# Mixture of experts on TensorE: 64-row products placed on both halves of the array, bias added in the activation, first weight copies held back

## What was changed

The fifth weight tile becomes 64 rows high and half as wide: blocks 0, 2, 4 of its output columns lie in partitions 0 to 63, blocks 1, 3, 5 in partitions 64 to 127. It is copied for every slot to `own_half`. The four full products of two blocks are issued first, then the two 64-row products, one on each half of the array's rows. The bias of the first product leaves the matmul and becomes the per-partition `bias` operand of ScalarE's activation, so that each activation covers one block instead of two; its values are copied once per slot from `bfc`. The wait for `xb` moves behind the first eight matmuls. The first copies of a narrow slot's first-product weights wait until the rows of slots 0 and 1 are transposed (`xs_t`).

```diff
-        xb = [sb(f"xb{u}", [66, WIDE], f16) for u in range(2)]
+        xb = [sb(f"xb{u}", [128, WIDE], f16) for u in range(2)]
+        bfc = sb("bfc", [128, E, HB])
...
-                            nc.vector.scalar_tensor_tensor(w_up[4][0:64, e, :], fcs[w][0:64, HID:2 * HID], WSCALE,
-                                                           w_up[1][0:64, e, :], ALU.mult, ALU.subtract).then_inc(fs_lo, 1)
+                            full = fcs[w][0:64, HID:2 * HID].rearrange("p (j s n) -> p s j n", s=2, n=128)
+                            high = w_up[1][0:64, e, :].rearrange("p (j s n) -> p s j n", s=2, n=128)
+                            for s in range(2):
+                                last = nc.vector.scalar_tensor_tensor(
+                                    w_up[4][64 * s:64 * s + 64, e, 0:HID // 2].rearrange("p (j n) -> p j n", n=128),
+                                    full[:, s, :, :], WSCALE, high[:, s, :, :], ALU.mult, ALU.subtract)
+                            last.then_inc(fs_lo, 1)
...
             def _(sp):
...
+                def half_in(p):
+                    e = expert(p)
+                    if p >= 2:
+                        sp.wait_ge(fc_done, ONE + NP * (p - 1))
+                    sp.dma_start(own_half[p % 2][:, :], w_up[4][:, ds(e, 1), 0:HID // 2].rearrange("p e n -> p (e n)"))\
+                        .then_inc(half_ld[p % 2], 16)
+
+                def first_in(p, former):
+                    e = expert(p)
+                    if former is not None:
+                        sp.wait_ge(fc_done, ONE + NP * (former + 1))
+                    else:
+                        sp.wait_ge(xs_t, ONE + 2)
+                    for k in range(4):
+                        sp.dma_start(own_up[k][:, :], w_up[k][:, ds(e, 1), :].rearrange("p e n -> p (e n)")).then_inc(up_ld, 16)
...
+                half_in(0)
+                half_in(1)
+                first_in(narrow[0], None)
+                second_in(narrow[0], None)
+                after = dict(zip(narrow, narrow[1:]))
+                for p in range(2, SL):
+                    half_in(p)
+                    if p - 2 in after:
+                        first_in(after[p - 2], p - 2)
+                    if p - 3 in after:
+                        second_in(after[p - 3], p - 3)
...
                 def up(s, e):
                     u = s % 2
                     pe.wait_ge(xs_in, ONE + s + 1)
-                    pe.wait_ge(xb_in, ONE + s + 1)
...
-                    for m in range(HB):
-                        for k in range(5):
-                            n = width(s)
-                            x = xb[u][:, 0:n] if k == 4 else xs[u][:, (k % 3) * n:(k % 3 + 1) * n]
-                            last = nc.tensor.matmul(ps[:, NP * u + m // 2, (m % 2) * n:(m % 2 + 1) * n],
-                                                    w[k][:, m * 128:(m + 1) * 128], x, start=(k == 0), stop=(k == 4))
-                        if m % 2:
-                            last.then_inc(fc_done, 1)
+                    n = width(s)
+                    place = [ps[:, NP * u + m // 2, (m % 2) * n:(m % 2 + 1) * n] for m in range(HB)]
+                    for pair in ((0, 5), (2, 1), (3, 4)):
+                        for m in pair:
+                            for k in range(4):
+                                nc.tensor.matmul(place[m], w[k][:, m * 128:(m + 1) * 128],
+                                                 xs[u][:, (k % 3) * n:(k % 3 + 1) * n], start=(k == 0), stop=False,
+                                                 skip_group_check=True)
+                        if pair[0] == 0:
+                            pe.wait_ge(xb_in, ONE + s + 1)
+                            pe.wait_ge(half_ld[u], 16 * (s // 2 + 1))
+                        else:
+                            pe.wait_ge(alone, 3 * s + (2 if pair[0] == 2 else 3))
+                        for m in pair:
+                            rows = slice(64 * (m % 2), 64 * (m % 2) + 64)
+                            x = xb[u][rows, 0:n] if m % 2 else xs[u][rows, n:2 * n]
+                            last = nc.tensor.matmul(place[m], own_half[u][rows, m // 2 * 128:(m // 2 + 1) * 128], x,
+                                                    start=False, stop=True, skip_group_check=True)
+                            last.then_inc(fc_done if m in (1, 3, 4) else alone, 1)
...
+                def bias_of(s):
+
+                    e = act.value_load(owner[ORDER[s]:ORDER[s] + 1, 0:1], min_val=0, max_val=E - 1)
+                    if s >= 2:
+                        act.wait_ge(hw_done, ONE + NP * (s - 1))
+                    nc.scalar.activation(own_bfc[s % 2][:, :], bfc[:, ds(e, 1), :].rearrange("p e m -> p (e m)"), ACT.Copy)\
+                        .then_inc(own_in, 1)
...
-                        nc.scalar.activation(hw[u][:, i, 0:2 * width(s)], ps[:, NP * u + i, 0:2 * width(s)], ACT.Gelu_apprx_tanh,
-                                             scale=1.0 / WSCALE).then_inc(hw_done, 1)
+                        for a in range(2):
+                            last = nc.scalar.activation(hw[u][:, i, a * n:(a + 1) * n], ps[:, NP * u + i, a * n:(a + 1) * n],
+                                                        ACT.Gelu_apprx_tanh, bias=own_bfc[u][:, 2 * i + a:2 * i + a + 1],
+                                                        scale=1.0 / WSCALE)
+                        last.then_inc(hw_done, 1)
                     if s + 2 < SL:
                         bias_rows(s + 2)
+                        bias_of(s + 2)
```

More of the change, by code:

```diff
@@ L54, with program @@
 ORDER = [0, 1, 2, 3, 16, 4, 5, 17, 6, 7, 18, 8, 9, 19, 10, 11, 20, 12, 13, 21, 14, 15, 22]
-def program(nc, x, consts, wqkvb, wo, gate, wfc, bias, wproj, out):
+def program(nc, x, consts, wqkvb, wo, gate, wfc, bias, bias_fc, wproj, out):
     f32, f16 = mybir.dt.float32, mybir.dt.float16
@@ L88, in program @@
         d_x = dram("d_x", (TP, NT, 2 * C), f16)
-        d_b = dram("d_b", (2, E * (HID + C)), f16)
+        d_b = dram("d_b", (2, E * C), f16)
         cst = sb("cst", [128, CW])
@@ L129, in program @@
         gts = sb("gts", [HC + 1, 2, E])
-        bq = sb("bq", [64, E * (HID + C) // 64])
-        bqh = sb("bqh", [64, E * (HID + C) // 64], f16)
-        bql = sb("bql", [64, E * (HID + C) // 64], f16)
+        bq = sb("bq", [64, E * C // 64])
+        bqh = sb("bqh", [64, E * C // 64], f16)
+        bql = sb("bql", [64, E * C // 64], f16)
         tri = sb("tri", [128, TP], f16)
@@ L787, in _ @@
                             sp.dma_start(bq[:, :], bias).then_inc(s_gt, 16)
+                            sp.dma_start(bfc[:, :, :].rearrange("p e m -> p (e m)"), bias_fc).then_inc(s_gt, 16)
                         if c + 3 < NC:
@@ L832, in chain @@
                         pool.wait_ge(g_prep, done[0])
-                    pool.wait_ge(s_gt, 32)
+                    pool.wait_ge(s_gt, 48)
                     chain(nc.gpsimd.tensor_copy(gth[:, :, :], gts[:, :, :]))
@@ L844, in _ @@
                     chain(nc.gpsimd.tensor_copy(ident16[:, :], ident))
-                    for u in range(2):
-                        chain(nc.gpsimd.memset(xb[u][64:66, :], 1.0))
                 @block.vector
@@ L1241, in _ @@
                 for k, part in enumerate((bqh, bql)):
[L1242 to L1245, removed]
+                    sp.dma_start(d_b[k:k + 1, :].rearrange("a (q n) -> (a q) n", q=64), part[:, :]).then_inc(s_bp, 16)
                 with sp.Fori(0, B // 2) as r:
@@ L1251, in _ @@
                             .then_inc(st_x[u], 16)
[L1252 to L1255, removed]
+                sp.wait_ge(s_bp, ONE + 32)
+                sp.dma_start(bpw[:, :, :].rearrange("p e n -> p (e n)"), d_b[:, :]).then_inc(s_bp, 16)
+                sp.wait_ge(s_bp, ONE + 48)
                 for u in range(4):
@@ L1489, in program @@
         early_g = sb("early_g", [1, 1])
-        own_up = [sb(f"own_up{k}", [128, HID], f16) for k in range(5)]
+        own_up = [sb(f"own_up{k}", [128, HID], f16) for k in range(4)]
+        own_half = [sb(f"own_half{u}", [128, HID // 2], f16) for u in range(2)]
+        own_bfc = [sb(f"own_bfc{u}", [128, HB]) for u in range(2)]
         own_ph = sb("own_ph", [128, HB * C], f16)
@@ L1498, in program @@
         rw_ld = [ctx.enter_context(nc.semaphore(f"rw_ld{u}")) for u in range(RB)]
-        up_ld, down_ld = (ctx.enter_context(nc.semaphore(n)) for n in ("up_ld", "down_ld"))
+        up_ld, down_ld, own_in, alone = (ctx.enter_context(nc.semaphore(n)) for n in ("up_ld", "down_ld", "own_in", "alone"))
+        half_ld = [ctx.enter_context(nc.semaphore(f"half_ld{u}")) for u in range(2)]
         s_ysc = [ctx.enter_context(nc.semaphore(f"s_ysc{u}")) for u in range(YB)]
@@ L1505, in _, with expert @@
             def _(sp):
[L1506 to L1509, removed]
-                    for k in range(5):
[L1511 to L1517, removed]
+                def expert(p):
```

(46 more changed lines are left out.)

## What the kernel has to compute

```python
def _L0_ffn_ref(x, gate_w, gate_b, w_fc, b_fc, w_proj, b_proj):
    ...
    scores = xf @ gate_w.T + gate_b
    top_s, top_i = jax.lax.top_k(scores, TOP_K)          # TOP_K = 2, E = 8
    gates = jax.nn.softmax(top_s, axis=-1)
    ...
    for j in range(E):
        h = jax.nn.gelu(xf @ w_fc[j].T + b_fc[j], approximate=True)   # 192 -> 768
        y = h @ w_proj[j].T + b_proj[j]                                # 768 -> 192
        out = out + comb[:, j:j + 1] * y
```

## The kernel as it stood

| | before |
|---|---|
| median of 3 runs | 473.39 us (468.39 to 473.91) |
| time of the profiled execution | 475.64 us |
| its span | 473.9 us |
| TensorE busy (matmul) | 353.7 us, 75% |
| VectorE busy | 282.4 us, 60% |
| ScalarE busy | 190.3 us, 40% |
| GpSimd busy | 251.6 us, 53% |
| matmuls | 8080 |
| TensorE busy, 320 to 440 us of the span | 19.5 to 20.0 of each 20 us |
| ScalarE busy, 320 to 440 us of the span | 4.8 to 5.7 of each 20 us |
| GpSimd busy, 340 to 440 us of the span | 13.7 to 15.1 of each 20 us |
| granted TensorE clock, 300 to 316 / 318 to 460 us | 0.50 / 1.00 |

### Profiler output for the unedited kernel

How to read it: one execution, slowest core, us unless ns; L and a number is a source line. 1 busy time by engine, 2 the same in 40 slices (tenths; PEclk the granted TensorE clock), 3 DMA queues, 4 the chain that set the end, 5 groups by cost and what they waited for, 6 DMA issues and landing times. The chain is left out here.

```text
span 473.9 us, 19838 instructions
## 1 busy us (share of the span) xinstructions
PE 353.7 (75%) x8080; PEld 284.2 (60%) x8080; DVE 282.4 (60%) x627; ACT 190.3 (40%) x436; POOL 251.6 (53%) x309
## 2 busy tenths in 40 slices
PE   0568878786368789999983650289999999999960
PEld 0346555554246667777762540269988988888850
DVE  2636576688504447777765579634766666566450
ACT  3446575544222547777754540123231322322300
POOL 1342222789499963555550530434877766778351
PEclk9958797855555769999985555569999999999995
DMA  5013224325596227888740240331455565556431
GB/s 206 10 50 106 100 100 150 117 101 174 122 240 204 75 76 231 251 247 244 218 153 1 71 169 33 96 106 19 97 140 127 120 153 140 115 118 178 88 36 16
DMA packets 45544, 59.20 MB, mean 125 GB/s; under 512 B 13567, under 2 KB 39709, under 8 KB 45231
## 3 DMA queue, kind: packets, MB, share of 16 engines
q1 hardware_dynamic: 34609, 36.61, 24.3%
q0 software_dynamic: 10288, 20.06, 19.2%
q10 hardware_dynamic: 592, 1.77, 1.2%
HBM read 30.05 MB, written 16.45 MB: 98 GB/s over the span
## 5 line engine op out<-in xcount | busy, mean ns | idle before, releaser
L1689 POOL DMA_INDIRECT out<-yo,give x39 | 65.2, 1673 | 46.7 <-DMA out<-yo,give 24.9
L1549 PE MATMUL ps<-xs,w_up 128*128 128x256 f16 x384 | 57.9, 280 | 2.4 <-ACT hw L1619 1.7
L1673 POOL DMA_INDIRECT row<-d_x,take x39 | 39.7, 1019 | 36.1 <-POOLq L1236 24.5
L1608 ACT ACTIVATE xb<-xs 64x256 f16<-64x256 f16 (+1 forms) x23 | 8.8, 384 | 105.7 <-DVE xs L1630 105.7
L1549 PEld LDWEIGHTS ps<-xs,w_up 128*128 x384 | 37.7, 99 | 12.0 <-issue 4.0
L1658 DVE TENSOR_TENSOR hl<-hw,hh 128x512 f16<-128x512 f32 (+1 forms) x69 | 42.7, 619 | 2.4
L804 POOL TENSOR_SCALAR kx<-kvt,cst 128x192 f32<-128x192 f32 x32 | 29.2, 922 | 17.5 <-PE ps L1105 13.2
L1666 DVE TENSOR_SCALAR yo<-ps,slot_gate 128x192 f32<-128x192 f32 x39 | 14.8, 414 | 38.8 <-PE ps L1573 37.9
L1619 ACT ACTIVATE hw<-ps 128x512 f32<-128x512 f32 (+1 forms) x69 | 31.3, 514 | 6.0 <-PE ps L1549 6.0
L632 PE MATMUL ps<-wqh,tTh 96*128 96x384 f16 (+1 forms) x64 | 25.6, 399 | 9.1 <-DVE tTl L534 6.9
L1573 PE MATMUL ps<-pjh,hh 128*128 x192 | 31.8, 248 | 0.2
(11 more groups left out here) (251 smaller groups left out, 974.9 us busy)
## 6 DMA issues: line engine op xcount, KB each, us to landing
own_up<-w_up SPq DMA_DIRECT2D x28, 192.0 KB
pjs<-wproj POOLq DMA_DIRECT2D x7, 576.0 KB, 7.2
d_kv<-kvw SPq DMA_DIRECT2D x8, 384.0 KB, 2.5
d_pt<-w_up SPq DMA_DIRECT2D x16, 192.0 KB, 2.7
kvt<-d_kv SPq DMA_DIRECT2D x16, 192.0 KB, 4.0
pt<-d_pt SPq DMA_DIRECT2D x16, 192.0 KB, 3.0
x_sb<-wfc POOLq DMA_DIRECT2D x8, 384.0 KB, 5.7
fcs<-wfc POOLq DMA_DIRECT2D x6, 384.0 KB, 4.6
```

The costliest lines, as they stand in the source:

```text
L1549: last = nc.tensor.matmul(ps[:, NP * u + m // 2, (m % 2) * n:(m % 2 + 1) * n], w[k][:, m * 128:(m + 1) * 128], x, start=(k == 0), stop=(k ...
L1673: nc.gpsimd.indirect_dma_start(row[s % RB][:, half, :], None, d_x.rearrange("p t c -> (p t) c"), bass.IndirectOffsetOnAxis(ap=take[:, at:a ...
L1689: nc.gpsimd.indirect_dma_start(out, bass.IndirectOffsetOnAxis(ap=give[:, at:at + 1], axis=0), yo[s % YB][:, half, :], None, compute_op=ALU ...
```

## Forecast, written ahead of the run

The prediction took TensorE to bound the expert stage, its chain of waits almost without a gap. From 473.4 us it took 5 and 2.5 us off and added 0.5, giving about 466.4 us, range 461 to 472.

## On the chip

The kernel now needs 0.65% more time.

The changed kernel takes 475.5 us (median of 18 runs, 471.20 to 478.07), the kernel before, on the same chips, 473.58 us (18 runs). The ratio is 1.0065 with a 95% interval of 1.0033 to 1.0097: 0.3 to 1.0% slower, about 3 us, where 7 us less were forecast.

What follows compares the result with a forecast made beforehand.

Steps and rivals of the forecast that it cites:

- The pairs save 6.5 us, I count 5: Expert stage, first products: overlapping 64-row products save 5.3 us in wide slots, about 1.2 in narrow ones; 5 us counted.
- The held first copies save 2.5 us on the path: Start of expert stage: delaying one expert's weight copies shortens the 5.63 us wait for the first gathered rows by 2.5 us.
- ScalarE gets 0.46 us more in a wide slot, and that costs nothing: Expert stage: six activations instead of three add 0.46 us per wide slot, about as much per narrow one; nothing counted.
- Half a microsecond for the later release of blocks: Expert stage: output blocks are released later, counted as half a us lost.
- Sixteen more copies cost nothing while TensorE is busy: Expert stage: sixteen more 96 KB copies of the fifth weight tile add no time while TensorE is busy.
- The way named as the strongest to the other side: Expert stage: ScalarE delays buffers around each narrow slot by over 1 us, seven times, and pairs do not overlap; about 479 us.

## Looking back

### Why the prediction was wrong

**The main cause.** Pairing the 64-row products lengthens TensorE's work instead of shortening it. In each slot the array goes from 128 rows to 64 and back three times, and each round trip exposes two weight loads, 0.207 us together (their own records are 0.09 and 0.10 us long), the same at 256 and at 128 columns; an overlapped pair gives back one product, 0.109 us at 256 columns and 0.055 us at 128. That makes 3 x (0.207 - 0.109) = 0.29 us lost in a wide slot (measured 3.92 against 3.62 us with the transposes) and 3 x (0.207 - 0.055) = 0.46 us in a narrow one (2.48 against 2.02 us), some 8 us over 16 wide and 7 narrow slots. With the 64-row pairs alone replaced by as many 66-row products (the fifth term of the sum then takes the wrong rows, the work is the same) and all else of the change kept, the kernel took 469.88 us, 0.9955 of the kernel before, where the changed kernel took 475.5 us, 1.0065 of it; the expert stage fell from 152.7 to 145.1 us. With six round trips a slot in place of three it took 492.5 us in its one run.

The Trainium skill, "TensorEngine Tiling (Array Packing)", section Tiling Modes, has the rule: "Changing tiling mode (not just tile) drains the TensorE". The traces agree: ahead of each pair no weight load ran for 0.21 us, where the loads of full products follow each other almost without a gap, and the way in and out cost 0.207 us.

**Step by step.**

- "The pairs save 6.5 us, I count 5": this step failed, in sign. That the two products of a pair overlap was right; the trace after has them start and end together. The evidence for it was a group of 1536 small matmuls of the mixer at 14 ns each, all of one row count. It showed overlap within one arrangement of the array and said nothing about leaving it. The step took 1.5 us off for weights that load one after the other inside the pair; these loaded at the same time. What had to be priced was the load that could no longer run under the neighbouring full products. Instead of 5 us gained, 7.6 us were lost.
- "The held first copies save 2.5 us on the path": right in kind. The wait for the first gathered rows fell from 5.63 to 4.03 us, 1.6 us; with this part alone it was 3.76 us and the kernel took 471.4 against 473.2 us. The term was too large by 0.9 us. The copies of the first two slots' 64-row weights, which still come first, were not in the estimate.
- "ScalarE gets 0.46 us more in a wide slot, and that costs nothing": the size was too small, the consequence right. These are ScalarE's activations of the kernel after:

```profile
L1669 ACT ACTIVATE hw<-ps,own_bfc 128x256 f32<-128x256 f32 x96 | 36.8, 480 | 3.4 <-PE ps L1588 3.4
...
L1669 ACT ACTIVATE hw<-ps,own_bfc 128x128 f32<-128x128 f32 x42 | 11.7, 372 | 1.3 <-issue 1.3
```

Over 16 wide slots 36.8 us are 2.30 us a slot, against 24.8 us or 1.55 us before, 0.75 us more; over 7 narrow ones it is 1.67 against 0.93 us, 0.74 us more. The step took the 0.37 us of a 256-column activation without a bias operand for one with it, which takes 0.48 us, and it added up single durations, although activations in a row overlap (six of 0.48 us would be 2.88 us). ScalarE went from 15.3 to 23.6 us of the 60 us from 340 to 400, and no wait of TensorE in the stage is put down to it any more.

- "Half a microsecond for the later release of blocks": no such cost shows, and the step missed a gain of 4.7 us. The kernel with 66-row products has the same late release, and its stage is 4.7 us shorter than the one before. The prediction took TensorE's chain for one almost without a gap; behind the six narrow slots that a wide one follows it had gaps. There the kernel with 66-row products is 3.7 us faster in sum: 1.8 us ahead of the next wide slot, and 1.9 us in the first products of the two wide slots that come then. Another 0.9 us lies in the first two slots, where the granted clock rose sooner: in the kernel before, with its first transpose at 309.2 us, it was 0.50 up to 316 us, 0.82 from 316 to 318 and 1.00 from then on; with 66-row products, first transpose at 303.9 us, it was 0.50 up to 308 us, 0.58 from 308 to 310 and 1.00 from then on. By an estimate from these figures the rise came 1.7 us earlier in the stage, which is worth about 0.8 us. These lines are TensorE's waits for ScalarE or for nothing that the profile shows, from 310 to 460 us, first of the kernel before, then of the kernel after (waited for: us in total, times, longest us):

```profile
PE ps L1549 <- ACT hw L1619: 1.7, 5, 0.5
...
PE ps L1549 <- issue: 0.6, 2, 0.3
```

```profile
PE ps L1577 <- issue: 1.2, 3, 0.6
```

The waits put down to ScalarE are gone, those put down to nothing have doubled. That the wait for ScalarE's copy of the rows now stands behind eight matmuls is the likely reason for a part of the gain; it was not tried alone, and the cause of the 3.7 us behind the narrow slots stays open.

- "Sixteen more copies cost nothing while TensorE is busy": nothing speaks against it; from 340 to 400 us the transfer engines' share went from 0.59 to 0.61 on average, and no wait of TensorE for a copy shows.
- The way named as the strongest to the other side, 479 us by ScalarE's register reads and doubled activations together with pairs that do not overlap, was not what happened: the pairs overlapped, no wait of TensorE in the stage was put down to ScalarE, and the slowdown came from what lies between pair and full product. That 479 us is nearer to the measured 475.5 us than the forecast is chance.

**The account.** In the profiled executions: 1.6 us gained at the start, 7.6 us lost by the pairs, 4.7 us gained by the rest of the change within the stage, together 1.3 us lost from the beginning of the wait for the first rows to the last matmul. The medians differ by 1.9 us and the ratio says 1.6 to 4.6 us. Each of the three terms comes from one profiled execution of each kernel; three executions with the expert code of the kernel before (once as it was, once with the first copies held, once with other work ahead of the experts) had stages of 149.5 to 150.2 us.

**What stays open.** In two kernels the totals gained less than the traces of the expert stage would have it: with 66-row products the stage and its start are 6.4 us shorter than before, the total 2.1 us (0 to 4.2). In the changed kernel they are 1.3 us longer, the total 3.1 us (1.6 to 4.6). The wait for the first rows began 299.9 and 301.0 us into the span in the two profiles in which the granted clock from 60 to 120 us was 0.82 (66-row products, six round trips), 303.4 us in the one with 0.77 (two narrower operations per expert), and 303.5 to 305.1 us into it in the four in which it was 0.72 to 0.74 (the kernels before and after, the first copies held alone, all 64-row products of a slot in one group). That the clock makes the difference is not shown; that spread hides what the change may cost ahead of the experts. VectorE's two narrower operations per expert, which the change adds to that part, are not it: alone they gave a ratio of 0.999 (0.9962 to 1.0018).

### What to carry to other kernels

Two half-height products side by side are cheap (the pair took 0.21 us, as much as a single one), but going from full-height to half-height matmuls and back cost 0.21 us of exposed weight loads, so it pays only where a whole run of half-height work stands together. An estimate from these figures: at 256 columns a pair gives back 0.109 us, so two overlapped pairs per change only break even, and at 128 columns it takes four. No kernel here had more than one pair per change. A contraction of 64 rows left over among tiles of 128 is better kept at full height (66 rows ran at full pace), as in the kernel before. Gathering the pairs of several blocks behind one change was not tried. And evidence of overlap read from a uniform stretch says nothing about the seams: look for the weight load's idle time in front of the first matmul of a new shape.

### What was not expected of the hardware

- The cost of a change of row count did not depend on the width of the products: 0.207 us both at 256 and at 128 columns, with the loads of 64 rows (0.09 us) and of 128 rows (0.10 us) alike exposed. Inside a run of 64-row products on the same rows, loads are hidden as they are among full ones (six products in 0.76 us).
- 66 of 128 rows were enough to count as full height: 0.22 us for two products and no loss at the seams.
- An activation with a per-partition bias and 256 columns took 0.480 us on average, with 128 columns 0.372 us; without the bias operand 128x256 took 0.366 us in the kernel before. That the operand alone makes the difference was not tried apart.
